# Folding head 0 behind head 1's multiplications on VectorE

### What is the reference?

```python
# attention: k = v = ctx, q = layernorm(x)
kv  = einsum('bhil,bhjl->bijhl', k_, v_)          # products of two channels of a head
y   = irfft(rfft(kv, n=2L) * rfft(ssm_kernel, n=2L))[..., :L]
out = einsum('bijhl,bhil->bjhl', y + kv * D, q_)  # multiplied by q and summed over i
x = x + out
# feed-forward
h = gelu(bit_linear(layernorm(x), w1, b1))
x = x + bit_linear(h, w2, b2)                     # rms norm, 8-bit activations, sign(w) * mean|w|
```

### What was edited?

In the ordinary turn (tiles 3 to 15) `fold` of head 0 no longer stands between head 0's and head 1's multiplications. It comes after both of head 1's, ahead of the scale of the tokens (`largest_of_tokens`, `scale_tokens`, `unscale_tokens`) and head 1's own fold. Tile 2 had this order already, and the first two tiles have lists of their own, which stay.

```diff
                 if attend:
                     variance2(*one)
-                if start != 2:
-                    fold(*now, 0, attend)
                 if start == 2:
                     sum_weights(12)
                 multiply_q(*now, 1, 0)
...
                 if start == 3:
                     total_of_weights(1)
-                if start == 2:
-                    fold(*now, 0, attend)
+                fold(*now, 0, attend)
                 if attend:
                     largest_of_tokens(*one)
                     scale_tokens(*one)
```

### What did one profiled run look like?

The page is one execution under the profiler, slowest core; times in us unless marked ns, Lnnn a source line. Parts: engine busy times, 40 slices in busy tenths (PEclk is TensorE's granted clock), DMA queues, the critical chain, the costliest instruction groups (busy, mean ns, idle before and its releaser), DMA issues.

```text
span 343.8 us, 6263 instructions
## 1 busy us (share of the span) xinstructions
PE 320.2 (93%) x1600; PEld 209.0 (61%) x1600; DVE 285.7 (83%) x710; ACT 259.2 (75%) x456; POOL 239.1 (70%) x330
## 2 busy tenths in 40 slices
PE   7898975996999999999999999999999999998874
PEld 7776753462675757475756666575757575753432
DVE  1689897689799797979797979889797979699872
ACT  2599897596968788786969696969788796854941
POOL 3368884749687878787868878787878787563320
PEclk9999988698999999999999999999999999999999
DMA  4999799549273655638191827274554623240112
GB/s 116 268 339 289 218 300 236 141 107 186 74 152 98 130 129 107 153 77 184 43 217 31 175 84 158 79 146 106 115 145 101 159 64 73 55 56 0 33 31 61
DMA packets 61569, 44.98 MB, mean 131 GB/s; under 512 B 45964, under 2 KB 46000, under 8 KB 61552
## 3 DMA queue, kind: packets, MB, share of 16 engines
q1 hardware_dynamic: 61408, 44.52, 53.6%
q10 hardware_dynamic: 144, 0.26, 0.3%
HBM read 29.73 MB, written 4.29 MB: 99 GB/s over the span
## 4 chain that ended last, share of the span: by engine, by line
PE 67%; DVE 16%; ACT 6%; DMA 4%; issue 4%; SPq 1%; POOL 0%; DVEq 0%; ACTq 0%; POOLq 0%
PE ps_y L578 34%; PE ps_f L686 12%; PE ps_y L625 7%; PE ps_f L625 7%; ACT abs_dump L954 2%; DMA y_out<-in_L_ffn_w 2%; DVE gmaxs L1366 2%; DVE folded_head L1282 2%; PE ps_t L592 2%; DVE folded_head L1283 1%; DVE z L1271 1%; PE ps_t L540 1%; PE ps_t L551 1%; DVE z L1265 1%; PE ps_f L633 1%
## 5 line engine op out<-in xcount | busy, mean ns | idle before, releaser
L578 PE MATMUL ps_y<-prod,band 128*128 128x288 f32 x640 | 164.7, 411 | 0.9 <-DMA band<-kern_reversed 0.9
L578 PEld LDWEIGHTS ps_y<-prod,band 128*128 128x128 f32 x640 | 118.6, 192 | 32.1 <-DMA band<-kern_reversed 1.1
L1110 POOL TENSOR_TENSOR prod<-c_ext 128x1024 f32<-128x1024 f32 x31 | 74.4, 2418 | 1.5 <-ACT c_ext L840 1.5
L1118 POOL TENSOR_TENSOR folded_head<-folded_head 128x352 f32<-128x352 f32 (+1 forms) x62 | 51.0, 843 | 27.8 <-DVE folded_head L1283 27.8
L1265 DVE TENSOR_TENSOR z<-ps_y,q_ext 128x384 f32<-128x384 f32 x64 | 35.3, 551 | 27.6 <-PE ps_y L578 26.3
L686 PE MATMUL ps_f<-w2s,gq_t 128*128 128x512 bf16 x208 | 47.2, 379 | 0.0
L1271 DVE TENSOR_TENSOR z<-ps_y,q_ext 128x512 f32<-128x512 f32 x64 | 43.4, 679 | 0.0
L1366 DVE TENSOR_REDUCE gmaxs<-g 128x1 f32<-128x512 f32 x56 | 34.9, 671 | 3.3 <-ACT g L908 3.3
L625 PE MATMUL ps_y<-w1s,xq_t 128*128 128x512 bf16 x128 | 32.5, 398 | 3.9 <-DMA xq_t<-xq 3.9
L933 ACT ACTIVATE g<-g,rounder,to_int 128x1024 f32<-128x1024 f32 x27 | 33.3, 1234 | 3.6 <-DVE to_int L1333 3.6
L686 PEld LDWEIGHTS ps_f<-w2s,gq_t 128*128 128x128 bf16 x208 | 20.3, 98 | 23.8
(11 more groups left out here) (171 smaller groups left out, 512.5 us busy)
## 6 DMA issues: line engine op xcount, KB each, us to landing
band<-kern_reversed SPq DMA_DIRECT2D x32, 256.0 KB, 4.0
w_stage<-in_L_ffn_w SPq DMA_DIRECT2D x10, 512.0 KB, 10.4
x_in<-in_x SPq DMA_DIRECT2D x16, 256.0 KB, 3.6
x_res<-in_x SPq DMA_DIRECT2D x16, 256.0 KB, 4.3
out<-y_out SPq DMA_DIRECT2D x16, 256.0 KB, 2.9
c_in<-in_ctx SPq DMA_DIRECT2D x15, 256.0 KB, 3.6
y_out<-in_L_ffn_w SPq DMA_DIRECT2D x2, 512.0 KB, 10.2
gq_t<-in_L_ffn_w SPq DMA_DIRECT2D x2, 512.0 KB, 9.1
```

What stands on the lines that cost most here:

```text
L578: last = nc.tensor.matmul(ps_y[lb][:, SKIP:NPR], band[p][:, head, at:at + P], prod[p][:, mb, head, SKIP:], start=(mb == 0), stop=(mb == lb))
L1110: pe_.tensor_tensor(*products_of(p, half), ALU.mult).then_inc(prod_ready[half], 1)
L1118: pe_.tensor_tensor(into, into, other, ALU.add).then_inc(sum_step, 1)
```

### What were the times without the change?

| | |
|---|---|
| median of 3 runs | 343.65 us |
| profiled execution, its own time | 345.53 us |
| span of its profile | 343.8 us |
| TensorE matmul busy | 320.2 us (93%) |
| TensorE weight load busy | 209.0 us (61%) |
| VectorE busy | 285.7 us (83%) |
| ScalarE busy | 259.2 us (75%) |
| GpSimd busy | 239.1 us (70%) |
| chain that ended last, by engine | PE 67%, DVE 16%, ACT 6%, DMA 4%, issue 4% |
| GpSimd waiting for VectorE's fold (L1118 <- L1283) | 27.8 us in 28 waits |

### What was expected?

TensorE was taken as the bound, 18.47 us a tile. A delay of 3.73 less 2.03 and 1.22 left 0.48 us, with handover about 0.65; some 12 tiles gave 8 us: 351.5 us, between 345.0 and 357.0.

### What happened to the run time?

The kernel now needs 5.4% more time.

The changed kernel took 363.03 us (median of 4 runs) against 343.63 us before (4 runs); the ratio is 1.0542, with a 95% interval of 1.0489 to 1.0596. The changed kernel's profiled execution took 363.29 us, with a span of 361.5 us against 343.8.

What follows compares the result with a forecast made beforehand.

Steps and rivals of the forecast that it cites:

- The direction and the loop: Slower: late fold of head 0, late GpSimd sum, late factors, waiting TensorE, late convolution, next late fold; chance 0.75 over 1%.
- GpSimd's sum of head 0 would start some 3.7 us later: GpSimd, start of head 0's sum: delayed 3.73 us because the fold ends at 178.65.
- GpSimd's waits of 2.03 us: GpSimd's list behind head 0's sum: earlier waits of 1.43 and 0.60 us absorb part of the delay.
- the factors' slack of 1.22 us: Factors ready at 191.37, taken by TensorE at 192.59: another 1.22 us to absorb the delay.
- The price of the order: Each tile: 0.48 us left after waits and slack, plus handover and restart, about 0.65 us.
- 0.1 to 0.3 for handover and TensorE's restart: Each tile: handover between engines and restart of a waiting TensorE add 0.1 to 0.3 us.
- an overlap with VectorE only as a way for GpSimd to become faster: GpSimd's instructions run half a microsecond a tile shorter, TensorE never waits, 343.7 us; chance 0.21 for within 1%.
- Twelve tiles at 0.65 us: Whole run: the loop repeats over some 12 tiles at about 0.65 us, 8 us in all.
- The rival for the cause: Posed for the experiments: VectorE's wait for head 1's convolution (0.61 us) costs the time, GpSimd follows; no chance given.

### Why was the prediction wrong?

The main cause of the 5.4%: moving head 0's fold behind head 1's multiplications put GpSimd into a loop that is longer than TensorE's own work on a tile, 20.0 us against 18.47 in the traces. The fold comes late, so does GpSimd's sum of it, so do the factors that GpSimd makes further down its list; TensorE waits for them, and the convolution behind that wait holds up the next fold. Of the 1.52 us more for each tile, 0.57 come from the order, and 0.95 from GpSimd's sum, which now runs beside VectorE's fold of head 1 and is longer there. The loop is shown by undoing it on GpSimd alone. With two small pieces of GpSimd's list moved (the second bias ahead of head 0's sum, the bias factors ahead of the products of c) and VectorE's changed order kept, the kernel took 343.21 us, against 343.7 before the change, and a tile 18.47 us.

- **The direction and the loop were right.** The forecast said that VectorE would stand idle ahead of head 1's multiplications, that GpSimd's sum of head 0 would start some 3.7 us later, that GpSimd's waits of 2.03 us and the factors' slack of 1.22 us would be used up, and that TensorE would then wait for the factors in every tile. The trace shows each of these; TensorE waits 0.67 us for the factors where it had not waited. Moving only the second bias out of the way took 1.22 us off each tile, the very length of that instruction, with VectorE's and TensorE's lists as they were: a loop through GpSimd gives that.
- **The price of the order was about right, in part by luck.** The forecast had 0.48 us a tile and 0.1 to 0.3 for handover and TensorE's restart, 0.65 in all. With head 1's fold done by reductions over pairs, which takes the collision away, a tile took 19.04 us, 0.57 over 18.47, and the kernel 352.24 us. But two terms were off against each other. The slack of 1.22 us was counted to 192.59, the transpose's place in the chain. The timeline before has it start at 192.42, 1.05 us behind the factors (ready at 191.37), and in the changed kernel it still needs 0.06 us behind them; so 0.99 us could be used, and 3.73 - 2.03 - 0.99 = 0.71 us were left. No row showed 0.1 to 0.3 us for handover and restart: that handover is the 0.06 us, and the granted clock of the ten tiles was 1.00 before and after. The row of the timeline before:

```profile
192.42 0.22 PE L602 MATMUL ps_b<-ident_bf,factors 128*128 128x128 bf16 x1
```

- **The step that failed: every instruction of GpSimd was carried over at its old length.** The forecast named an overlap with VectorE only as a way for GpSimd to become faster, half a microsecond a tile. The overlap made it slower by 0.96. Head 0's sum had run beside head 1's multiplications, which read one input from PSUM, and took 2.95 us. Now it starts 0.65 us ahead of the fold of head 1, whose two inputs both lie in SBUF, runs beside it, and takes 3.91. As GpSimd is in the loop, this came on top in full: 0.57 + 0.95 = 1.52 us a tile, against the forecast's 0.65. The trace before had such a place: the first addition of head 1's fold, beside GpSimd's bias, took 1.20 us, and head 0's, of the same shape, 0.89. The Trainium skill, "SBUF — State Buffer", section "Who interferes with whom", states that a VectorE instruction with two SBUF inputs contends with a GpSimd instruction that reads SBUF, and that the later one to issue waits for the whole of the other. The trace agrees, with 2.27 us in place of 1.62 for two additions beside the fold, and 1.63 beside reductions with one input.
- **The sum over tiles and the end.** Twelve tiles at 0.65 us gave the forecast 8 us, 351.5 us with an upper bound of 357. Measured in the spans are 15.2 us over ten tiles and 3.1 us behind them, less 0.6 at the start. The forecast had no term for the end. Of the 3.1 us, 2.1 lie in the last tile, where TensorE waits not for the factors but for VectorE's own sum of the last head: 2.07 us in place of 0.63, and still 2.06 us with both pieces of GpSimd's list moved. What lengthens that sum was not tested by itself.
- **The rival for the cause fell.** It said that VectorE's new order costs the time by its own wait for head 1's convolution, and that GpSimd only follows. With both pieces of GpSimd's list moved VectorE still waits 0.80 us ahead of the first of head 1's multiplications (0.61 in the changed kernel, and 0.53 ahead of the second), and the time is 343.21 us. With head 0's fold between the two multiplications this wait is 0.80 us as well, and the time is 346.33 us. The 1% that is left there comes with the same sort of collision, head 1's fold against GpSimd's bias (x_b 1.93 us in place of 1.27), and with waits for the factors of up to 0.67 us; that this collision is its cause was not tested.

### What carries over to other kernels?

An engine with a low busy share (here GpSimd, 66% in the changed kernel) can still set the time when its work starts late and runs in a fixed order. Follow what the moved result releases through that engine's list, count its waits as the slack, and see whether the path comes back to the moved instruction; if it does, what exceeds the slack is paid in every tile, and moving a piece of that list into the wait can give it all back. When a move makes two engines run side by side that had not, don't carry durations over: look in the trace for the same instruction beside the same kind of neighbour.

### What did the runs show of the hardware?

Two-input VectorE additions and GpSimd additions on SBUF nearly take turns. With head 0's fold between head 1's two multiplications, GpSimd's addition ended at 175.58, VectorE's fold (issued at 175.10) at 176.33, GpSimd's bias (issued at 175.53) at 177.46, and the fold's second addition (issued at 176.25) at 178.01. Behind the end of its forerunner each took 0.55 to 1.13 us, though 0.68 to 1.27 by itself; the rest of its shown length, 0.48 to 1.21 us, is the wait. The trace books that wait as busy time, so it stands in no view of waits.

The collision was in the kernel before as well, where it cost nothing: GpSimd's norm, on 128x1 elements, took 1.21 us beside head 0's fold and 0.55 us in the changed kernel, where no fold is beside it, and its lengthening fell into a wait. The same holds for the first addition of head 1's fold, 1.20 us beside GpSimd's bias, which ended at 179.14; behind it GpSimd's sum of head 1 waited for the fold, and TensorE for neither. The two rows of the norm, of the timeline before and of the timeline of the changed kernel:

```profile
173.44 1.21 POOL L1130 TENSOR_TENSOR norm<-var,minus_half 128x1 f32<-128x1 f32 x1 [0.61 <-DVE var L1309]
```

```profile
179.32 0.55 POOL L1130 TENSOR_TENSOR norm<-var,minus_half 128x1 f32<-128x1 f32 x1
```

A float32 reduction over pairs, which writes the same 704 sums from one view of 1408 elements, took 1.64 us, against 0.88 for the addition of two views when nothing was beside it, and left GpSimd's additions beside it at 1.63 and 0.39 us.
